# Buffers on multiples of 64 bytes, and slices of 512 or 128 columns instead of 500 or 125, in a graph layer on one core

**Profiler page.** The page is one execution under the profiler, slowest core; times in us unless marked ns, Lnnn a source line. Parts: engine busy times, 40 slices in busy tenths (PEclk is TensorE's granted clock), DMA queues, the critical chain, the costliest instruction groups (busy, mean ns, idle before and its releaser), DMA issues. The chain is left out here.

```text
span 1069.3 us, 17329 instructions
## 1 busy us (share of the span) xinstructions
PE 1044.5 (98%) x5104; PEld 865.8 (81%) x5104; DVE 820.5 (77%) x1474; ACT 702.4 (66%) x1229; POOL 557.6 (52%) x800
## 2 busy tenths in 40 slices
PE   8899999999999999999999999999999999999994
PEld 7788888888888888888787788888888888888883
DVE  4786767585858585858746988988888888888876
ACT  3655455555545555554748878787878788887875
POOL 6221333232323323210153868687878788877787
PEclk9999999999999999999999999999999999999997
DMA  7799633232223223242455555555555455555321
GB/s 235 211 375 371 216 70 68 54 64 59 59 59 59 59 59 60 58 94 63 107 92 196 169 153 181 150 168 161 171 168 162 158 162 174 175 159 151 118 72 71
DMA packets 75362, 144.60 MB, mean 135 GB/s; under 512 B 8960, under 2 KB 11133, under 8 KB 75197
## 3 DMA queue, kind: packets, MB, share of 16 engines
q1 hardware_dynamic: 63162, 112.65, 33.0%
q0 software_dynamic: 12160, 31.46, 14.2%
HBM read 91.36 MB, written 52.72 MB: 135 GB/s over the span
## 5 line engine op out<-in xcount | busy, mean ns | idle before, releaser
L501 POOL DMA_INDIRECT pre_table<-agg,add_now x36 | 61.3, 1704 | 227.8 <-PE ps L750 112.7
L293 PE MATMUL ps<-w_hi,ut_hi 128*128 128x512 f32 x316 | 131.1, 415 | 0.2 <-DVE ut_lo L1666 0.2
L293 PE MATMUL ps<-ft_hi,w_hi 128*128 128x500 f32 x320 | 125.6, 392 | 1.1 <-DVE ft_lo L1455 1.1
L295 PE MATMUL ps<-ft_hi,w_lo 128*128 128x500 f32 x320 | 125.1, 391 | 0.0
L293 PE MATMUL ps<-xt_hi,w3a_hi 128*128 128x512 f32 (+1 forms) x320 | 123.7, 386 | 0.8 <-DVE xt_lo L1643 0.8
L294 PE MATMUL ps<-w_lo,ut_hi 128*128 128x512 f32 x316 | 124.3, 393 | 0.0
L295 PE MATMUL ps<-w_hi,ut_lo 128*128 128x512 f32 x316 | 124.3, 393 | 0.0
L294 PE MATMUL ps<-ft_lo,w_hi 128*128 128x500 f32 x320 | 123.9, 387 | 0.0
L295 PE MATMUL ps<-xt_hi,w3a_lo 128*128 128x512 f32 (+1 forms) x320 | 123.2, 385 | 0.0
L294 PE MATMUL ps<-xt_lo,w3a_hi 128*128 128x512 f32 (+1 forms) x320 | 122.9, 384 | 0.0
L571 POOL TENSOR_TENSOR x_again<-x_again,beta_row 128x512 f32<-128x512 f32 (+1 forms) x79 | 119.5, 1521 | 0.2
(11 more groups left out here) (150 smaller groups left out, 2822.5 us busy)
## 6 DMA issues: line engine op xcount, KB each, us to landing
pre_table<-b_row SPq DMA_DIRECT2D x20, 1024.0 KB, 5.9
x_row<-in_x SPq DMA_DIRECT2D x78, 256.0 KB, 4.0
x_again<-in_x SPq DMA_DIRECT2D x78, 256.0 KB, 2.8
pre_row<-pre_table SPq DMA_DIRECT2D x78, 256.0 KB, 4.1
out_rows<-o_row SPq DMA_DIRECT2D x78, 256.0 KB, 2.9
w_in<-in_L_gnn_W SPq DMA_DIRECT2D x5, 1024.0 KB, 8.2
ea_all<-in_edge_attr SPq DMA_DIRECT2D x1, 1125.0 KB
w3b_in<-in_L_gnn_W SPq DMA_DIRECT2D x1, 1024.0 KB, 25.8
```

The lines of the kernel that those rows point to most:

```text
L293: pe.matmul(out_, lhs[0], rhs[0], start=first, stop=False)
L295: return pe.matmul(out_, lhs[1], rhs[0], start=False, stop=last)
L501: pool.indirect_dma_start(out=pre, out_offset=bass.IndirectOffsetOnAxis(ap=add_now[:, j:j + 1], axis=0), in_=agg[:, j, :], in_offset=None, ...
```

**Timings so far.**

| | before |
|---|---|
| device time, median of 3 runs | 1070.88 us (1070.49 to 1071.75) |
| profiled execution, its own time | 1071.03 us, span 1069.3 us |
| TensorE busy in the span | 1044.5 us (98%) |
| VectorE, ScalarE, GpSimd busy | 77%, 66%, 52% |
| TensorE busy from 95 to 435 us (edges) | 84.91 to 84.96 of every 85.00 us |
| TensorE busy from 600 to 1000 us (nodes) | 100.00 of every 100.00 us |
| granted clock of TensorE, mean | 0.992 |
| products with W4, three groups | 316 each |
| products with `w3b`, three groups | 160 each |
| products with W1, three groups | 320 each, 128x500 |
| products with W2, three groups | 160 each, 128x500 |
| products of `w3a`, three groups | 320 each |

**Computes.**

```python
h        = mish(concat([x[src], x[dst], edge_attr]) @ W1 + b1)   # 5000 edges, 1088 -> 512
messages = mish(h @ W2 + b2)                                     # 512 -> 512
agg      = segment_sum(messages, dst, 10000)
u        = mish(concat([x, agg]) @ W3 + b3)                      # 10000 nodes, 1024 -> 512
y        = x + u @ W4 + b4
x        = layernorm(x + layernorm(y) * gamma + beta)            # layernorm over 512
```

**Patch.** The buffer `e_buf` and the buffer `ea_cat` begin on multiples of 64 bytes. The slices of `ft`, `eat` and `ht` become 512 columns wide, of which the first 500 are used; those of `mt` and `same` become 128 wide, of which the first 125 are used. One of the equality matrices of the last group moves onto space that was laid out already. No product gets another shape and no order changes; the writes of `mt` now step over the unused three columns of each tile.

```diff
+    def align():
+        at[0] = -(-at[0] // 64) * 64
...
+    align()
     e_buf = place("e_buf", [P, 2, H], F32)
...
-    ft = [place(f"ft_{s}", [P, XC, GE], F32R) for s in ("hi", "lo")]
-    eat = place("eat", [P, GE], F32R)
+    ft = [place(f"ft_{s}", [P, XC, H], F32R) for s in ("hi", "lo")]
+    eat = place("eat", [P, H], F32R)
     at_xg = at[0]
     xg = place("xg", [P, 2 * GT, H], F32)
     at_h = at[0]
-    ht = [place(f"ht_{s}", [P, KC, GE], F32R) for s in ("hi", "lo")]
-    mt = [place(f"mt_{s}", [P, KC, GE], F32R) for s in ("hi", "lo")]
-    same = place("same", [P, GT, LE], F32R)
+    ht = [place(f"ht_{s}", [P, KC, H], F32R) for s in ("hi", "lo")]
+    mt = [place(f"mt_{s}", [P, KC, GT, P], F32R) for s in ("hi", "lo")]
+    same = place("same", [P, GT, P], F32R)
     same_below = place("same_below", [P, GT, LE], F32)
+    align()
     at_ea = at[0]
     ea_cat = place("ea_cat", [P, GT, P], F32R)
...
-    same_last = [place(f"same_last{j}", [P, (j + 1) * LE], F32R) for j in range(GT)]
+    same_last = [place(f"same_last{j}", [P, (j + 1) * LE], F32R) for j in range(GT - 1)]
+    same_last.append(place("same_last3", [P, GT * LE], F32R, at_ea_all + RING * H * 4))
...
-                lanes = slice(j * LE, (j + 1) * LE)
                 for c in range(KC):
-                    mm = split_matmul(pe, ps[0:LE, z_bank(g, j), :], [m[:, c, lanes] for m in mt],
+                    mm = split_matmul(pe, ps[0:LE, z_bank(g, j), :], [m[:, c, j, 0:LE] for m in mt],
                                       [w[:, c, :] for w in w3b], c == 0, c == KC - 1)
...
+                    act.activation(mt[0][:, b % KC, :, 0:LE], f_buf[:, b % 2, 0:GE].rearrange("p (j n) -> p j n", n=LE),
+                                   ACT.Copy).then_inc(mish_hi_ready, 1)
```

More of the change, by code:

```diff
@@ L149, in gnn_kernel @@
     w1e_in = place("w1e_in", [P, H], F32, at_z)
-    assert at_h + (XC + 2 * KC) * H * 4 <= at_ea and 2 * KC * GE * 4 <= (XC + KC) * H * 4
+    assert at_h + (XC + 2 * KC) * H * 4 <= at_ea and 2 * KC * H * 4 <= (XC + KC) * H * 4
     w3a = [place(f"w3a_{s}", [P, KC, H], F32R, at_w1 + i * KC * H * 4) for i, s in enumerate(("hi", "lo"))]
@@ L783, in w1_part @@
                 return split_matmul(pe, ps[:, BLOCK + mb, 0:GE], [w[:, c, mb * P:(mb + 1) * P] for w in w1],
-                                    [f[:, c, :] for f in ft], first, last)
+                                    [f[:, c, 0:GE] for f in ft], first, last)
             def w1e_part(mb, first=False):
@@ L789, in w1e_part @@
                 o = ps[:, BLOCK + mb, 0:GE]
-                pe.matmul(o, w1e[0][:, cols], eat, start=first, stop=False)
-                return pe.matmul(o, w1e[1][:, cols], eat, start=False, stop=not first)
+                pe.matmul(o, w1e[0][:, cols], eat[:, 0:GE], start=first, stop=False)
+                return pe.matmul(o, w1e[1][:, cols], eat[:, 0:GE], start=False, stop=not first)
             def w1_product(g, behind_first=None):
@@ L814, in w2_block @@
                     mm = split_matmul(pe, ps[:, BLOCK + mb, 0:GE], [w[:, c, cols] for w in w2],
-                                      [h[:, c, :] for h in ht], c == 0, c == KC - 1)
+                                      [h[:, c, 0:GE] for h in ht], c == 0, c == KC - 1)
                 mm.then_inc(block_done, 1)
@@ L834, in sum_tile @@
                 o = ps[0:LE, z_bank(g, j), :]
-                pe.matmul(o, same[0:LE, j, :], zs[0][0:LE, j % 2, :], start=True, stop=False)
-                pe.matmul(o, same[0:LE, j, :], zs[1][0:LE, j % 2, :], start=False, stop=True).then_inc(sum_done, 1)
+                pe.matmul(o, same[0:LE, j, 0:LE], zs[0][0:LE, j % 2, :], start=True, stop=False)
+                pe.matmul(o, same[0:LE, j, 0:LE], zs[1][0:LE, j % 2, :], start=False, stop=True).then_inc(sum_done, 1)
             def keep_warm(bank, n):
@@ L1106, in mish_hi @@
                         act.wait_ge(z_done, GT * g)
-                act.activation((ht if b < KC else mt)[0][:, b % KC, :], f_buf[:, b % 2, 0:GE], ACT.Copy).then_inc(mish_hi_ready, 1)
+                if b < KC:
+                    act.activation(ht[0][:, b, 0:GE], f_buf[:, b % 2, 0:GE], ACT.Copy).then_inc(mish_hi_ready, 1)
+                else:
+                    act.activation(mt[0][:, b % KC, :, 0:LE], f_buf[:, b % 2, 0:GE].rearrange("p (j n) -> p j n", n=LE),
+                                   ACT.Copy).then_inc(mish_hi_ready, 1)
             def mish_blocks(g, first_block, before_last=None, after_exp=None):
@@ L1129, in ft_hi @@
                         act.wait_ge(block_done, NB * (g - 1) + KC)
-                act.activation(ft[0][:, c, :], ps[:, TURN + c % 2, 0:GE], ACT.Copy).then_inc(ft_hi_ready, 1)
+                act.activation(ft[0][:, c, 0:GE], ps[:, TURN + c % 2, 0:GE], ACT.Copy).then_inc(ft_hi_ready, 1)
             def z_hi(g, j):
@@ L1429, in block_lo @@
                 i = NB * g + b
-                t = ht if b < KC else mt
                 dve.wait_ge(mish_hi_ready, i + 1)
-                dve.tensor_tensor(t[1][:, b % KC, :], f_buf[:, b % 2, 0:GE], t[0][:, b % KC, :].bitcast(F32),
-                                  ALU.subtract).then_inc(mish_split, 1)
+                if b < KC:
+                    dve.tensor_tensor(ht[1][:, b, 0:GE], f_buf[:, b % 2, 0:GE], ht[0][:, b, 0:GE].bitcast(F32),
+                                      ALU.subtract).then_inc(mish_split, 1)
+                else:
+                    dve.tensor_tensor(mt[1][:, b % KC, :, 0:LE], f_buf[:, b % 2, 0:GE].rearrange("p (j n) -> p j n", n=LE),
+                                      mt[0][:, b % KC, :, 0:LE].bitcast(F32), ALU.subtract).then_inc(mish_split, 1)
             def mish_blocks(g, first_block, n=KC, before_last=None, after_n=None):
@@ L1454, in ft_lo @@
                 dve.wait_ge(ft_hi_ready, XC * g + c + 1)
-                dve.tensor_tensor(ft[1][:, c, :], ps[:, TURN + c % 2, 0:GE], ft[0][:, c, :].bitcast(F32),
+                dve.tensor_tensor(ft[1][:, c, 0:GE], ps[:, TURN + c % 2, 0:GE], ft[0][:, c, 0:GE].bitcast(F32),
                                   ALU.subtract).then_inc(ft_split, 1)
@@ L1459, in ea_out @@
                 dve.wait_ge(turned_ea, g + 1)
-                dve.tensor_copy(eat, ps[:, TURN, 0:GE]).then_inc(eat_ready, 1)
+                dve.tensor_copy(eat[:, 0:GE], ps[:, TURN, 0:GE]).then_inc(eat_ready, 1)
             def ea_split(g):
@@ L1481, in same_dst @@
                 for j in range(GT):
-                    dve.tensor_scalar(same[0:LE, j, :], ps[0:LE, TURN + 1, j * LE:(j + 1) * LE],
+                    dve.tensor_scalar(same[0:LE, j, 0:LE], ps[0:LE, TURN + 1, j * LE:(j + 1) * LE],
                                       dst_sum[0:LE, j:j + 1], None, ALU.is_equal).then_inc(same_part_ready, 1)
                 dve.wait_ge(same_part_ready, GT * (g + 1))
-                dve.tensor_tensor(same_below[0:LE], same[0:LE].bitcast(F32),
+                dve.tensor_tensor(same_below[0:LE], same[0:LE, :, 0:LE].bitcast(F32),
                                   below[0:LE].rearrange("p (a n) -> p a n", a=1).to_broadcast([LE, GT, LE]),
```

**After the run.** About level: a run takes 0.16% less time than it did.

The change brought almost nothing. The kernel takes 1070.24 us (median of 12 runs, 1067.06 to 1071.35) where the kernel before takes 1071.06 us (median of 12, 1068.96 to 1072.68); the ratio is 0.9984, 95% interval 0.9976 to 0.9992, so 1.7 us less by the ratio (0.9 to 2.6; the two medians are 0.8 us apart), against the 9 us of the forecast. The profiled execution took 1070.20 us.

What follows compares the result with a forecast made beforehand. TensorE, busy for 98% of the span, was taken to bound the kernel; 5.4 us (W4), 2.7 (`w3b`), 0.5 (equality matrices) and some tenths from DMA and transposes made about 9 us off 1070.9: 1062 us, range 1055 to 1067.

Steps and rivals of the forecast that it cites:

- one price, 5.7 ns: Products with an off stationary operand: 232.0 ns each against 226.3 ns for aligned W3 products, so 5.7 ns each.
- The products with W4: Node part, `ut` stationary and 32 bytes off: 948 products at 5.7 ns each, 5.4 us to be gained.
- The products with `w3b` and the equality matrices: Stationary operands off: 480 products with `w3b` give 2.7 us, some 90 of equality matrices 0.5 us.
- That TensorE bounds the kernel and only the distance between starts counts: TensorE is busy for 98% of the span, without a gap in the node part; only the distance between matmul starts counts.
- No gain for W1 and W2: W1 with `ft` moving at all four offsets takes 226.8 ns; no gain expected there, nor for W2.
- The picture that reads go in pieces of 64 bytes: W1's moving reads: 2000 bytes need 32 pieces from each of the four starts, so 500 columns cost what 512 do.
- The way to the other side: Banks or other engines' traffic cost the 5.7 ns; strided `mt` writes delay `w3b` products: 1073 us; slower by over 0.2%: 0.03.

**Why the prediction was wrong.**

The forecast took one price, 5.7 ns for a stationary operand off a multiple of 64 bytes, from a comparison of different groups of products, and counted it 1518 times. The kernel became 1.7 us faster, where that sum had 8.6. The main cause is twofold, one part for each large term.

The products with W4 (5.4 us forecast, 1.6 measured) gain only once their chain has settled, and it is cut on every tile. With the new starts they settle at 226.7 ns (233.3 with the old ones, both replayed alone), but in the layer they come behind 8 transposes, run in for nine products at 231 ns on the average, and have only twelve. So 19 ns a tile were won of some 79 that twelve settled products would give. With the twelve products of each tile done twice in a row, the two layouts parted by 7.3 us, against 1.7 us for the change itself. That it is the transposes that cut the chain is inferred, as no run took them away: the W3 products, which follow the W4 products directly, stand at 227 ns from their first on. Transposes ahead do not always bring such a run-in: with everything TensorE reads 4 bytes off there was none in the same place.

The products with `w3b` and the equality matrices (3.2 us less forecast, 0.8 more measured) have a stationary operand of 125 columns, and that alone is enough for the slow distance: one pair of operands with good starts, repeated on an otherwise idle core, settled at 226.7 ns with 128 columns and at 233.3 with 125.

Point by point:

- That TensorE bounds the kernel and only the distance between starts counts: right. It was busy in 400.00 of 400 us of the node part before and after.
- That starts can cost time: right. With all that TensorE reads, weights and identity apart, 4 bytes off a multiple of 32, the kernel took 1082.14 us, 11 us more.
- The step that failed: "an off stationary operand seems to cost 5.7 ns", read from W3 products (226.3) beside those with W4 and `w3b` (232.0) and multiplied by all 948 + 480 + 90. Between the compared groups three things differed, not one. The W4 group is only twelve long and follows transposes: undoing its misalignment gave 1.6 ns a product, 1.6 us in all, where 5.4 us were counted. The products with `w3b` have a stationary operand of 125 columns, and their replay settles at 233.3 ns with the new starts and 232.9 with the old; the change made them 1.1 ns slower, 0.5 us, where 2.7 us less were counted. The equality matrices, 125 wide too, showed no gain (1869 ns for the eight of one group before, 1868 and 1876 in turn after). And being off 64 bytes was not the cause by itself: two starts on multiples of 64, but 64 bytes apart modulo 256, repeat at 233.3 ns.
- No gain for W1 and W2: nearly so. W1 stayed at 226.8 ns over 22 steps (some 27 ns less for the 96 of a group). W2 settles at 223.3 ns in every other group with the new starts and at 226.7 in the rest: 0.1 us in every other group of 36. Together they gave 1.4 us, almost as much as W4. The picture that reads go in pieces of 64 bytes, which the forecast gave for it, fell: with both starts of the repeated pair 32 bytes off, where that picture has one more piece for each, the distance stayed at 226.7 ns, and with the stationary start alone moved by 64 bytes, where it has none more, it went to 233.3.
- The way to the other side, that banks or traffic and not starts make the difference, was not it: 231.7 ns on a quiet core, beside three streaming engines and 150 GB/s of loads, and on banks 6 and 7 alike.
- The range of 1055 to 1067 was too narrow for a term that rested on a comparison of groups that differed in more than the thing compared. The forecast gave 0.88 to a gain over 0.2%; the gain was 0.16%.

The Trainium skill, page "TensorE: Matmul & The Clock Gate", section "Step-by-step: what each phase is for", says that the moving operand and the weight load read SBUF through two independent ports, so that loading the next weights does not steal bandwidth from the running product. The runs here do not bear out that the two are free of each other's addresses, and the measurement decides: shifting the stationary start alone from 0 to 64 bytes took the repeated pair from 226.7 to 233.3 ns, shifting both left it at 226.7. That the two reads meet somewhere is only argued from this.

**What to carry to other kernels.**

A difference between two groups of matmuls in a trace is the cost of one property only if nothing else differs: here the width of the stationary operand, the transposes ahead and the length of the chain differed too. Where every product loads its own weights of 128 columns, try starts of the stationary and the moving operand that agree modulo 256 bytes, and measure: the repeated pairs that agreed and stood on multiples of 32 bytes all settled at 226.7 ns, but a chain whose chunks lay 2112 bytes apart stayed at 231.7 with such starts. Keep the settled products in long chains; in groups of twelve between transposes this layer got a quarter of the steady gain. Do not count on it for a stationary operand of 125 columns, which stood at 233.3 ns with the same starts. A replay of the addresses on TensorE alone settles such a question more cleanly than the layer does, but it does not give the run-in: with transposes ahead of it as well, the replay settled at its fourth product, the layer at its eleventh.

**What the runs showed that I had not expected.**

- The distances between starts repeat to a nanosecond or two. Settled, they are 226.7 ns at 500, 504 and 512 columns (36 repeats of one pair each), but 228.1 at 508; 216.7 at 480, 120.0 at 256, 111.7 at 128. The Trainium skill, page "TensorE: Matmul & The Clock Gate", section "Wait — 56ns, not 53.3ns?", puts warm back-to-back products at N / 2.4 GHz plus some 2.5 ns, which gives an estimate of 215.8 at 512 columns. No float32r product of 512 columns with its own weight load settled under 226.7 in these runs, at a granted clock of 1.00, so the measurement decides.
- A stationary operand with fewer columns is not the faster one: the repeated pair took 226.7 ns with 128 columns, 228.9 with 112, 233.3 with 125 and 231.7 with 32.
- The same instructions at the same addresses can run at two rates: products with W2 at 226.7 and 223.3 ns in alternate rounds of the loop, steady within each.
- A stationary start 4 bytes off can be the fast case: with everything TensorE reads 4 bytes off, the products with W4 took 226 ns from the second of a tile on, where the kernel with 64-byte starts had 231 for the first ten.
- A moving start 4 bytes off is the dear one: 226.3 to 239 ns for the W3 products in the layer, 226.7 to 236.7 in the repeated pair.
